# LoRA stages: the masked rows repeated in four row blocks, four LoRA products in four blocks and banks

**Trace summary.** How to read it: one execution, slowest core, us unless ns; L and a number is a source line. 1 busy time by engine, 2 the same in 40 slices (tenths; PEclk the granted TensorE clock), 3 DMA queues, 4 the chain that set the end, 5 groups by cost and what they waited for, 6 DMA issues and landing times. The chain is left out here.

```text
span 1204.7 us, 17818 instructions
## 1 busy us (share of the span) xinstructions
PE 922.8 (77%) x5990; PEld 569.0 (47%) x5990; DVE 760.4 (63%) x1632; ACT 517.9 (43%) x1006; POOL 531.7 (44%) x419
## 2 busy tenths in 40 slices
PE   3789898778982985788887948953688897884993
PEld 1234243233661463454543638832455564453981
DVE  5799999983247146777747773354666663776334
ACT  1787868322222311455565731221144445672220
POOL 3599999881134027536002026747131200212672
PEclk9898998898996986899998988985799999897897
DMA  6532423008200006242403011113523410001122
GB/s 227 185 116 70 142 67 136 26 1 220 59 2 1 1 1 159 75 123 70 105 2 140 2 36 43 50 46 90 134 68 84 118 42 2 0 2 42 41 49 77
DMA packets 69952, 86.02 MB, mean 71 GB/s; under 512 B 5696, under 2 KB 57896, under 8 KB 67176
## 3 DMA queue, kind: packets, MB, share of 16 engines
q1 hardware_dynamic: 66920, 78.84, 22.2%
q0 software_dynamic: 2944, 6.04, 1.9%
HBM read 65.30 MB, written 19.14 MB: 70 GB/s over the span
## 5 line engine op out<-in xcount | busy, mean ns | idle before, releaser
L1416 DVE TENSOR_REDUCE at_max<-psum 128x4 f32<-128x1024 f32 (+1 forms) x128 | 147.0, 1161 | 104.5 <-PE psum L1229 104.5
L1521 ACT ACTIVATE at_e<-psum 128x1024 f32<-128x1024 f32 (+1 forms) x128 | 122.7, 959 | 111.5 <-PE psum L1256 110.8
L456 POOL TENSOR_TENSOR h_state<-h_state,c_rows 128x1024 f32<-128x1024 f32 x64 | 152.3, 2401 | 13.2 <-DVE h_state L539 12.7
L288 POOL TENSOR_TENSOR ln_rstd<-ln_var_eps,minus_half 128x4 f32<-128x4 f32 x37 | 39.0, 1055 | 256.9 <-DVE ln_var_eps L281 256.9
L539 DVE TENSOR_TENSOR_SCAN h_state<-psum,h_state 128x1024 f32<-128x1024 f32 x64 | 144.4, 2282 | 2.0 <-ACT psum L734 0.5
L598 PE MATMUL psum<-h_state,ident 128*128 128x512 f32 x256 | 124.4, 616 | 1.6 <-POOL h_state L456 1.5
L734 ACT ACTIVATE psum<-delta,pack_early 128x510 f32<-128x510 f32 x128 | 82.4, 679 | 51.2 <-DVE h_state L539 51.0
L1229 PE MATMUL psum<-at_k_stack,at_q_stack 96*128 96x256 bf16 (+1 forms) x512 | 85.0, 285 | 4.4 <-DMA at_k_stack<-at_k_parts 4.4
L1256 PE MATMUL psum<-at_q_stack,at_k_stack 128*128 128x256 bf16 (+1 forms) x512 | 81.7, 272 | 8.1 <-DVE at_max L1416 7.0
L2169 ACT ACTIVATE ex_h_t<-psum 128x512 f32<-128x512 f32 x46 | 27.5, 597 | 127.6 <-PE psum L2086 127.6
L1270 PE MATMUL psum<-at_e,at_v 128*32 128x256 f32 (+1 forms) x1024 | 79.0, 383 | 0.4 <-ACT at_v L1536 0.3
(11 more groups left out here) (310 smaller groups left out, 2076.2 us busy)
## 6 DMA issues: line engine op xcount, KB each, us to landing
c_rows<-bc_rows_scratch SPq DMA_DIRECT2D x32, 512.0 KB, 4.5
at_k_parts<-at_qk_parts SPq DMA_DIRECT2D x48, 192.0 KB, 6.7
at_q_stack<-at_q_parts SPq DMA_DIRECT2D x48, 192.0 KB
at_k_stack<-at_k_parts SPq DMA_DIRECT2D x16, 576.0 KB
toeplitz<-kernel_scratch SPq DMA_DIRECT2D x8, 1024.0 KB, 11.1
b_rows<-bc_rows_scratch SPq DMA_DIRECT2D x20, 256.0 KB, 4.9
e_w<-in_m_w_dram SPq DMA_DIRECT2D x2, 2048.0 KB, 10.0
at_q_parts<-at_qk_parts SPq DMA_DIRECT2D x16, 192.0 KB, 4.1
```

The source lines that it names most:

```text
L456: nc.gpsimd.tensor_tensor(h, h, cs[:, n:n + 1, :].to_broadcast([P, CH, BANK]), ALU.mult)\
L1416: nc.vector.tensor_reduce(mx[:, i, GS * j:GS * j + GS], slot_heads(("sq", s, i))[:, :, 0:key_end[i]], AX.X, ALU.max).then_inc(k["mx"], 1)
L1521: nc.scalar.activation(e[:, s % 2, i, :, lo:], slot_heads(unit)[:, :, lo:], ACT.Exp, scale=SCALE).then_inc(k["ex"], 1)
```

**Timings so far.**

| | before |
|---|---|
| time, median of 3 | 1204.62 us (1202.57 to 1207.83) |
| the profiled execution: time / span | 1206.05 us / 1204.7 us |
| mean granted clock of TensorE | 0.90 |
| busy over the span: TensorE / VectorE / ScalarE / GpSimd | 922.8 / 760.4 / 517.9 / 531.7 us |
| up products (L821), both stages, busy | 32.3 us |
| LoRA products (L827), both stages, busy | 31.9 us |
| second products (L836), both stages, busy | 29.6 us |

**Reference program.**

```python
# D, F, E, R = 128, 512, 8, 4
def L0_ffn(x):                                   # x is layer-normed
    logits = x @ gate_W.T + gate_b               # 8 experts
    top1 = argmax(softmax(logits))
    base = x @ wi_W.T + wi_b                     # 512 wide
    out = 0
    for i in range(8):
        lora = (x @ lora_A[i].T) @ lora_B[i].T   # rank 4
        out += (top1 == i) * (relu(base + lora) @ wo_W.T + wo_b)
    return out
x = x + L0_ffn(layernorm(x))
```

**Modification.** After the mask product, four small matmuls, one for each group, take the 32 rows of their group and write them four times, to partitions 0-31, 32-63, 64-95 and 96-127 of bank g; their weight `four_times` is four copies of an identity of 32, made by VectorE. ScalarE copies the four banks to `down_rows`. A LoRA product now takes 32 rows for weight and data, those of block f, and the four of a group are issued one after the other behind the group's four `up` products, each in its own bank, where before each stood behind its own `up`. In group 1 the first two `up` products wait for all four copies, since they write banks 2 and 3. The host's layout of the weights is as before: `w.lora_b` has the 32 rows of a group's weight at partitions 32g to 32g+31 of slice g, so slice f has them at block f.

```diff
--- before.py
+++ after.py
@@ -786,13 +786,15 @@
 
         logits_t = sb("logits_t", [P, BANK])
         down_t = sb("lora_down_t", [P, BANK])
+        four_times = sb("four_times", [P, FT, ER])
+        down_rows = sb("lora_down_rows", [P, GROUPS, BANK])
         logits = sb("logits", [P, TILES, EXP])
         best = sb("best", [P, TILES])
         hot = sb("hot", [P, TILES, EXP])
         hot_wide = sb("hot_wide", [P, GT, GROUPS, ER])
         order = sb("order", [P, EXP])
         h = sb("h", [P, 2, FT, BANK])
-        k = sems(nc, own, "lp xn xtp xt order g lc dc lt st hot ht dt hp h o x stats power", f"{name}_")
+        k = sems(nc, own, "lp xn xtp xt order g lc dc lt st hot ht sel dt rp dr hp h o x stats power", f"{name}_")
         ps = m.ps
         DOWN, LOG, LOG_TOK, HOT = 0, 1, 2, 3
         hidden_banks = (4, 5, 6, 7, 2, 3)
@@ -821,11 +823,15 @@
                 nc.tensor.matmul(ps[:, bank, :], w.wi[:, f * P:(f + 1) * P], m.xt[:, 2 * g:2 * g + 2, PAD:],
                                  start=True, stop=False, skip_group_check=True)
 
+            def repeat_down(g):
+                rows = slice(g * ER, (g + 1) * ER)
+                nc.tensor.matmul(ps[:, g, :], four_times[rows].rearrange("p f r -> p (f r)"), down_t[rows, :],
+                                 start=True, stop=True, skip_group_check=True).then_inc(k["rp"], 1)
+
             def lora(g, f):
-                bank = hidden_banks[(g * FT + f) % HB_N]
-
-                nc.tensor.matmul(ps[:, bank, :], w.lora_b[:, g, f * P:(f + 1) * P], down_t[:], start=False, stop=True,
-                                 skip_group_check=True).then_inc(k["hp"], 1)
+                bank, rows = hidden_banks[(g * FT + f) % HB_N], slice(f * ER, (f + 1) * ER)
+                nc.tensor.matmul(ps[:, bank, :], w.lora_b[rows, f, f * P:(f + 1) * P], down_rows[rows, g, :], start=False,
+                                 stop=True, skip_group_check=True).then_inc(k["hp"], 1)
 
             def second(pe, g):
                 pe.wait_ge(k["h"], FT * (g + 1))
@@ -867,14 +873,23 @@
                     ins = nc.tensor.transpose(ps[:, HOT, c * P:(c + 1) * P],
                                               hot_wide[:, c].rearrange("p g r -> p (g r)"), m.ident[:])
                 ins.then_inc(k["ht"], 1)
+                pe.wait_ge(k["sel"], 1)
                 pe.wait_ge(k["dt"], 1)
+                for g in range(GROUPS):
+                    repeat_down(g)
                 for g in range(GROUPS):
                     for f in range(FT):
                         n = g * FT + f
                         if g:
-                            if n >= HB_N:
+                            if g == 1 and f >= 2:
+                                pe.wait_ge(k["h"], f - 1)
+                            elif g == 1:
+                                pe.wait_ge(k["dr"], GROUPS)
+                            else:
                                 pe.wait_ge(k["h"], n - HB_N + 1)
                             up(g, f)
+                    pe.wait_ge(k["dr"], GROUPS if g else 1)
+                    for f in range(FT):
                         lora(g, f)
                     if g:
                         second(pe, g - 1)
@@ -888,6 +903,9 @@
                 nc.scalar.activation(logits_t[:], ps[:, LOG, :], ACT.Copy).then_inc(k["lc"], 1)
                 act.wait_ge(k["g"], 2)
                 nc.scalar.activation(down_t[:], ps[:, DOWN, :], ACT.Copy).then_inc(k["dc"], 1)
+                for g in range(GROUPS):
+                    act.wait_ge(k["rp"], g + 1)
+                    nc.scalar.activation(down_rows[:, g, :], ps[:, g, :], ACT.Copy).then_inc(k["dr"], 1)
                 for g in range(GROUPS):
                     for f in range(FT):
                         n = g * FT + f
@@ -901,6 +919,11 @@
             def _(dve):
                 for g in range(GROUPS):
                     normed_group(nc, dve, m, g, k["lp"], k["xn"])
+                for g in range(GROUPS):
+                    rows = slice(g * ER, (g + 1) * ER)
+                    ins = nc.vector.tensor_copy(four_times[rows], m.ident[rows, rows].rearrange("p (a r) -> p a r", a=1)
+                                                .to_broadcast([ER, FT, ER]))
+                ins.then_inc(k["sel"], 1)
                 dve.wait_ge(k["lt"], 1)
                 by_tile = ps[:, LOG_TOK, :].rearrange("p (c g e) -> p c g e", c=GT, e=32)
                 for c in range(GT):
```

**After the run.** Faster: a run takes 1.3% less time than it did.

| | before | after |
|---|---|---|
| median of 5 runs each | 1207.43 us (1202.57 to 1214.93) | 1193.13 us (1190.67 to 1201.10) |
| ratio | 1 | 0.9874, 95% interval 0.9843 to 0.9904 |
| the profiled execution: time / span | 1206.05 / 1204.7 us | 1201.10 / 1199.8 us |

The change made the kernel 1.3% faster; by the medians 14.3 us. The profiled execution of after is the slowest of its five, and its span is only 4.9 us shorter than that of before. So the span has to be cut into stages before it can be read. These are the busy times by window of the profiled execution of after, cut where VectorE begins to scale `x_norm`: ahead of the first LoRA stage, the first LoRA stage, the long convolution, the second LoRA stage, all that follows.

The account below looks back on a forecast made before the run. TensorE was taken to bound both LoRA stages. Groups 1 to 3 gain 3 x 2.1 us: 6.4 minus 0.5 for the head, about 6 us per stage, 12 for two, giving 1192.5 us, 8 in 10 between 1188 and 1199.

Parts of the forecast that it names:

- What binds: Both LoRA stages: TensorE binds from the masked rows on, busy 39.25 of 42 us at clock 1.00; fewer columns mean less time.
- The main cause: A group's four LoRA products, 3.43 us in a row, should run side by side in four row blocks and banks.
- The size of the gain: LoRA products of groups 1 to 3: 1.3 us per group, 0.4 for filling and block changes; gain 3 x 2.1 us.
- The head: Before group 1's first matmul: repeat about 1.1 us, four ScalarE copies of 0.60; about 3.9 us where 3.43 stood.
- What was to hide: In the LoRA stages, Relu, VectorE copies and stores hide under the second products; no size given.
- The other side: LoRA stages: f32 row blocks don't overlap, nothing saved; 5 us more per stage, 1215 us; chance of slower 0.05.

**Why the prediction was right.**

**What binds.** It was said that TensorE alone sets the time from the masked rows on, so that fewer streamed columns are less time. That held: before, a steady group of a LoRA stage was 10.44 us with TensorE busy for all of it at the full granted clock; after, it is 8.28 us, again all busy at 1.00.

**The main cause** of the measured 1.3% (1207.43 to 1193.13 us, ratio 0.9874, 0.9843 to 0.9904) is that the four LoRA products of a group, once in four different row blocks and next to each other, run side by side on TensorE: their part of the group went from 3.43 us (four of 0.86) to 1.28 us. This is shown and not only argued. With the four products put together but left at 128 rows the steady group stayed at 10.44 us and the kernel at a ratio of 0.9989 (0.9964 to 1.0014). With 32 rows each, but all four in one block, it was 10.83 us. With four blocks, but each product behind its own up product, it was 12.00 us and the kernel slower by 0.8% (0.45 to 1.1%). Only products that stand together and use four different blocks gave 8.28, with the repeat or without it.

**The size of the gain.** The prediction took 1.3 us for a group's LoRA, 0.9 of streaming and 0.4 for going to the blocks and back, and so 2.1 us less per group; it was 2.16. The 0.4 is confirmed by itself: each time to a block and back cost 0.39 us, both with all four products in one block (10.83 against 10.44 us, once per group) and with each product behind its own up product (12.00 against 10.44 us, four times per group). The page "TensorEngine Tiling (Array Packing)" of the Trainium skill (Tiling Modes, Key Properties) says that a change of tiling mode drains TensorE; the traces agree in that a change costs time, these 0.39 us for two changes. The page "TensorE: Matmul & The Clock Gate" of the Trainium skill (Measured speedup vs the span model) gives 3.07x for four row tiles; here 3.43 us became 1.28 with both changes counted, 2.7x, and 0.89 without them, 3.9x, so the page's figure lies between; the 0.89 us is 1.28 less the 0.39 of the other two layouts.

**The head.** This is the term that was mis-sized, by about 0.7 us per stage. The prediction let the repeat and the four copies cost 3.9 us before the first up product of group 1, where 3.43 us of LoRA products had stood, a loss of 0.5 us per stage. Measured from the end of the mask product, it was 3.39 us (402.01 to 405.40) where 3.59 had stood (400.96 to 404.55), a gain of 0.2 us: 1.27 us to the first copy as against 1.1, but the four ScalarE copies took 2.06 us in a row, where four times a single copy's 0.60 is 2.4, and of the 0.4 us that the forecast held for the steps between, 0.06 was needed. So the stages gained 6.36 and 6.60 us where about 6 was forecast, 12.96 us for two where 12 was. With the repeat and its copies left out the second stage was 2.04 us shorter still (49.71 against 51.75 us); this is what moving the rows costs, and it is about the gain of one group.

**What was to hide, hid.** The four Relus of a group now all start behind its LoRA products, and take 2.42 us (from 410.19 us on, in group 1 of the second stage). The next up products, which need their banks, start at 413.77, behind a second product of 3.67 us, and TensorE has no gap. The VectorE copies were hidden too, though not under the second products, as was said, but ahead of them, under the transposes and the gate products.

**The other side.** The fear was that f32 products, which take two passes each, would not overlap across row blocks, for 1215 us. Four products in 1.14 us, start to end, say that they do; a single such product, placed between two full ones, took 1.12 us.

**The rest of the time.** 1193.13 us against 1192.5 predicted, inside 1188 to 1199. That the two are 0.6 us apart is partly luck: the forecast took 12 us off the 1204.62 us known for the kernel before, whose median over five runs is 1207.43. The measured difference of 14.3 us by medians is 1.3 us more than the two stages give in the trace; the interval of the ratio is 3.7 us wide on either side of 15.2 us, and one execution differs from the next by several us ahead of the LoRA stages (275 to 282 us for the same instructions). What of that 1.3 us is real can't be told.

**What to carry to other kernels.**

Small-row matmuls paid here only when several of them stood next to each other in different row blocks: the same 32-row products were worth 21% of a group (10.44 to 8.28 us) together, and cost 4% in one block (10.83 us) and 15% (12.00 us) when full products stood between them. Each of the four wrote a bank of its own in all these kernels; whether they must isn't shown. Count the change to the blocks and back, 0.39 us here, once for each packet of such products. Longer packets than four were not tried. Getting the data to the four blocks may itself be done as four side-by-side products with a repeated identity and one copy per bank, about 2 us here, paid once per stage while the gain comes per group. A kernel whose runs differ by several us is read by its stages, and not by its span.

**What was not expected of the hardware.**

**The clock fell under a busy TensorE.** In the run in which the four LoRA products of a group followed each other in one 32-row block, TensorE was busy 4.52 of 4.52 us in the second stage, after 9 us at a granted clock of 1.00; the clock was 0.79 over these and 0.52 over the next 5.13 us of full products (the 1.2 GHz level). About 3 us were lost there beyond what the changes of block cost. It was no single case: in the first stage the clock was 0.71 over the four products and 0.65 over the 5.55 us behind them. With 128 rows in each of the four products it was 1.00 in both stages, and so it was with four blocks side by side (402.15 to 426.65 us of the changed kernel), although TensorE had gaps there. Why it fell is open: in the later groups of the same run the same four products in one block ran at 1.00.

**A VectorE copy of 32x128 took 4.55 us.** The four copies that make the repeated identity take 0.21 to 0.22 us as a rule, yet one of them took 4.55, and the four together took 5.24 us in the first stage and 5.25 in the second. The timeline of the changed kernel at that place:

```profile
389.23 4.52 POOL L816 TENSOR_TENSOR x_res<-x_res,pack_rows_late 128x2048 f32<-128x2048 f32 x1 [3.12 <-DVE x_norm L332]
389.28 4.55 DVE L924 COPY f_four_times<-ident 32x128 f32<-32x128 f32 x1
```

It started 0.05 us after GpSimd's addition to `x_res` and ended 0.08 us after it. The page "SBUF — State Buffer" of the Trainium skill (SBUF: two separate sides) says that VectorE in some modes and GpSimd share a port pair that one holds for its whole instruction while the other waits; these rows agree with it. It cost no time here, since the copies ended at 394.31 us and VectorE's next work, which waits for TensorE, started at 397.80. That is 3.5 us to spare, where copies of 0.22 us would have left about 8. The prediction had counted them as hidden, which held, but not as this long.
